# Late parts of w scaled and stored during the search, and a pause in the late loads

## The chip, the cores and the metric

One Trainium2 chip, one of its cores. The metric is the device time of one execution in microseconds (us), the median of several runs. "Span" is the part of an execution that the profile covers, from the first to the last instruction.

## The reference

`x` is 8192 x 128, `adj` is 8192 x 8192, all float32. Cut to what is computed:

```
def lap_mul(A, x):
    d = 1 / sqrt(sum(A, axis=-1))
    return d[:, None] * (A @ (d[:, None] * x))
h  = relu(layernorm(x))
z  = leaky_relu(lap_mul(adj, h) @ W1 + b1, 0.1)
d2 = max(|z_i|^2 + |z_j|^2 - 2 z_i.z_j, 0)
S  = exp(-sqrt(d2 + 1e-10) / 2), kept for the 4 nearest j of each i, else 0
out = x + (lap_mul(S + adj, h) @ W2 + b2)
```

The second `lap_mul` needs the degrees of `S + adj`, and these are known for a row only when its four nearest rows have been found. The kernel calls `w` the table h @ W2 with every row scaled by its second degree `deg2`.

## The kernel before, in words

`adj` lies transposed in memory in blocks of 128 x 2048 float32 (1 MB): 16 slabs of 512 output rows by 16 quads of 512 input rows. It is read three times. Tiles are 128 rows; there are 64. A "part" is 8 tiles of `w`, that is 2 quads; there are 8 parts.

1. Sweeps one and two (to about 1250 us) read `adj` twice, for the degrees and for z. h @ W2 is written to a table `hw2_table` in HBM.
2. The search, 64 tiles. For each tile TensorE forms the scores against all 8192 rows in six chunks, ScalarE copies each chunk out of PSUM into `rows[t % 2]` (line 738), and VectorE runs MAX8 (line 1012) and FIND_INDEX8 (line 1019) over 8192 scores. Every 8 tiles, `similarities` and `roots` on ScalarE and `sums2` and `degrees2` on VectorE turn the found scores into `kern` (the four weights of a row) and `deg2`, one or two tiles after the part is found.
3. Beside the search the third read of `adj` has begun. `EARLY_PARTS = 5` parts of `w` are loaded from `hw2_table` by SyncE (`load_hw2`), scaled by `deg2` on VectorE (`scale_w`, line 984), stored to `w_table` in HBM by ScalarE's DMA queue (line 701), split into high and low halves, and multiplied with 160 blocks of `adj`: ScalarE makes `a_hi` (line 717), GpSimd subtracts it to get `ring_lo` (line 537), TensorE multiplies (`product3`, lines 1202 to 1208). The sums of each part and slab go out to `partials`. The last four early blocks (`HELD`) are multiplied after the last chunk of the search.
4. The late stage: the last three parts (tiles 40 to 63, `w_late`) are multiplied in float32 with the last 96 blocks (`product_late`, line 1222), through a ring of 12 block buffers: eight new ones (`ring_more`, in the room of z) and the four of the search (`ring`). The first 12 late blocks take slabs 0 and 1: eight blocks with the quads of tiles 40 to 55, then four with tiles 56 to 63. From then on six blocks make a slab. `transposes` turns each finished slab (line 1245), four blocks after its last.
5. The gathers: GpSimd fetches the rows of `w_table` named by the search (`indirect_dma_start`, line 555), 16 DMAs a slab and 256 in all, into four buffers `gat`. ScalarE scales them by `kern` (line 790), VectorE adds them (`sum_near`, line 1039), and `output` (line 1049) adds the transposed product and stores.

Each engine runs its instructions in its written order, and waits on semaphores. What sets the order around the change:

- SyncE's queue, in the order of its program: block loads of the search; then it waits until FIND_INDEX8 of tile 62 is done (the table overlays `row0`, the score buffer of even tiles), loads all three late parts `w_late` in one DMA of 1.5 MB, and goes on with the late loads. The first eight late loads wait for the last score product, the next four for the last early products, all others for the late product that frees their slot.
- VectorE, on tile 63: MAX8, then `scale_w_late` over the 16 tiles 40 to 55, then FIND_INDEX8; then `sums2` and `degrees2` of part 7, then `scale_w_late` over tiles 56 to 63. In the final stage its order is `add_early(s + 1)` (line 1029, which needs the late products of slab s + 1 and its `part_in`), `sum_near(s)`, `output(s)`.
- ScalarE, after its last early block: waits for the 16 scaled tiles, stores them, saves the last two early groups (line 724; the second needs the last early product), then `similarities(7)` and `roots(7)`, the store of tiles 56 to 63, four loads of x, four loads of `part_in` from `partials`, and the scaling of the gathers.
- GpSimd: `ring_lo` for all early blocks, the adding DMAs of the last groups, four copies of b2 into `gat`, then it waits until all seven stores of `w` have landed (`w_stored`), and gathers.

Of the kernel before, what the change touches and what calls it, by code (L numbers as in the profile page):

```python
# [6 lines left out]
P = 128  # L7
N = 8192
D = 128
# [29 lines left out]
EARLY_BLOCKS = EARLY_PARTS * PART_QUADS * SLABS  # L39
EARLY_GROUPS = EARLY_PARTS * SLABS  # L40
EARLY_TILES = EARLY_PARTS * PART_TILES
RUNS = ((12, 22), (22, 33), (33, 43), (43, 54), (54, TILES))
HELD = 4
AHEAD = 3
# [8 lines left out]
def build(nc, x, at_blocks, w1, b1, w2, b2, out, w_table, hw2_table, partials):  # L53
# [75 lines left out]
    with ctx:  # L129
# [32 lines left out]
        hw1 = at(r3, "hw1", [P, TILES, D])  # L162
        y_lo = at(r3, "y_lo", [P, TILES, D], f32r)
        row0 = at(r3, "row0", [P, N])
        w_late = at(r3, "w_late", [P, TILES - EARLY_TILES, D])
        oT = [at(r3 + 12288 + 2048 * i, f"oT{i}", [P, SLAB]) for i in range(2)]
        GAT_BYTES = 4 * QT * ADDENDS * D
        outs = [at(r3 + 16384 + GAT_BYTES + 2048 * i, f"outs{i}", [P, QT, D]) for i in range(2)]
# [23 lines left out]
        w_part = [at(r7 + 8192 * i, f"w_part{i}", [P, PART_TILES, D]) for i in range(2)]  # L192
        w_part_lo = [at(r7 + 8192 * i, f"w_part_lo{i}", [P, PART_TILES, D], f32r) for i in range(2)]
        w_part_hi = [at(r7 + 8192 * i + 4096, f"w_part_hi{i}", [P, PART_TILES, D], f32r) for i in range(2)]
        near = at(r7, "near", [P, QT, D])
        v_all = sb("v_all", [P, TILES, 8])
        i_all = sb("i_all", [P, TILES, 8], u32)
# [61 lines left out]
        hw2_stored = sem("hw2_stored")  # L259
        hw2_loaded = [sem(f"hw2_loaded{i}") for i in range(2)]  # L260
        hw2_late_loaded = sem("hw2_late_loaded")
        folded = sem("folded")
        rowsum_ps = sem("rowsum_ps")
        rowsum_saved = sem("rowsum_saved")
# [130 lines left out]
        @block.sync  # L395
        def _(sp):
            sp.dma_start(xn[:, 0:PREP_TILES, :], x_tiles[:, 0:PREP_TILES, :]).then_inc(x_loaded, 16)
            sp.dma_start(w12[:, 0, :], w1).then_inc(small_loaded, 16)
            sp.dma_start(w12[:, 1, :], w2).then_inc(small_loaded, 16)
            sp.dma_start(b1c[:, :], b1.rearrange("(p a) -> p a", a=1)).then_inc(small_loaded, 16)  # L400
            sp.wait_ge(row0_clear, 1)
            sp.dma_start(b2row[0:1, :], b2.rearrange("(a d) -> a d", a=1)).then_inc(small_loaded, 16)

            def load(slab, q, slot):
                sp.dma_start(ring[:, slot, :], at_blocks[slab, q, :, :]).then_inc(block_loaded[slot], 16)


            for g in range(GROUPS):
                with sp.Fori(SPG * g, SPG * (g + 1)) as slab:
                    for pos in range(QUADS):  # L410

                        if pos < RING:
                            wait_alone(sp, added, slab * ADDS + (ADD_CREDIT + pos - 3))
                        else:
                            wait_alone(sp, added, slab * ADDS + (ADD_CREDIT + max(pos - RING, 1)))

                        if g and pos < RING:


                            later, later_before = (known(h) - mults_through(h, pos + QUADS - RING)  # L420
                                                   for h in (g, g - 1))
                            wait_alone(sp, multiplied, (slab - SPG * g) * (known(g) - later + later_before)
                                       + (MULT_CREDIT + mults_before(g) - later_before))
                        elif g and order1(g)[pos - RING][1]:
                            wait_alone(sp, multiplied, (slab - SPG * g) * known(g)
                                       + (MULT_CREDIT + mults_before(g) + mults_through(g, pos - RING)))
                        load(slab, order1(g)[pos][0], pos % RING)

            def slot_free(this):

                wait_alone(sp, halves, this[0] * HALVES + (HALF_CREDIT - HALVES * (RING - 1)))


            sp.wait_ge(added, ADD_CREDIT + SLABS * ADDS)
            for k, (slab, q) in enumerate(blocks2):
                if k < RING:

                    sp.wait_ge(multiplied, MULT_CREDIT + MULTS1 - known(GROUPS - 1)
                               + mults_through(GROUPS - 1, k + QUADS - RING))
                else:  # L440
                    sp.wait_ge(halves, (k - RING + 1) * HALVES + HALF_CREDIT)
                load(slab, q, k % RING)

            def load3(k):
                slab, q = blocks3[k]
                slot = slot3(k)
                if k < RING:
                    sp.wait_ge(halves, (READS2 - RING + k + 1) * HALVES + HALF_CREDIT)
                elif k < EARLY_BLOCKS:
                    sp.wait_ge(halves, products3(k - RING))  # L450
                elif late(k) < LATE_RING - RING:
                    sp.wait_ge(score_ps, TILES * NCHUNKS)
                elif late(k) < LATE_RING:
                    sp.wait_ge(halves, products3(EARLY_BLOCKS - RING + slot))
                else:
                    sp.wait_ge(late_done, late(k) - LATE_RING + 1)
                sp.dma_start(block3(k), at_blocks[slab, q, :, :]).then_inc(block_loaded[slot], 16)

            def load_hw2(part):
                sp.dma_start(w_part[part % 2][:, :, :], hw2_tiles[:, part_slice(part), :]).then_inc(hw2_loaded[part % 2], 16)  # L460

            def store_part(group):
                sp.wait_ge(part_saved, group + 1)
                sp.dma_start(partials[:, group * SLAB:(group + 1) * SLAB],
                             part_out[:, group % 2, :]).then_inc(part_stored[group % 2], 16)

            for k in range(RING):
                load3(k)
            sp.wait_ge(hw2_stored, 16 * PREPS)
            sp.wait_ge(sq_lo_made, SLABS)  # L470
            load_hw2(0)
            load_hw2(1)
            for k in range(RING, EARLY_BLOCKS):
                load3(k)
                done, i = divmod(k - RING, EARLY_BLOCKS // EARLY_PARTS)
                if i == 0 and 1 <= done < EARLY_PARTS - 1:
                    load_hw2(done + 1)
                group, i = divmod(k - 6, PART_QUADS)
                if i == PART_QUADS - 1 and 0 <= group < SLABS:
                    store_part(group)  # L480
            sp.wait_ge(row_free, TILES - 1)
            sp.dma_start(w_late[:, :, :], hw2_tiles[:, EARLY_TILES:TILES, :]).then_inc(hw2_late_loaded, 16)
            for k in range(EARLY_BLOCKS, READS3):
                load3(k)
            sp.wait_ge(w_stored, 16 * (EARLY_PARTS + 2))
            for i in range(2):
                sp.wait_ge(out_stored[i], 16 * (SLABS // 2))
# [74 lines left out]
        def _(act):  # L562
# [137 lines left out]
            def store_w(part):  # L700
                act.dma_start(w_tiles[:, part_slice(part), :], w_part[part % 2][:, :, :]).then_inc(w_stored, 16)

            def store_w_late(tiles):
                act.dma_start(w_tiles[:, tiles, :], w_late[:, tiles.start - EARLY_TILES:tiles.stop - EARLY_TILES, :]
                              ).then_inc(w_stored, 16)

            def w_high(part):
                act.wait_ge(w_made, part + 1)
                store_w(part)
# [16 lines left out]
            for t in range(TILES):  # L726
                if t >= 2:
                    act.wait_ge(row_free, t - 1)
                for part in range(PARTS - 1):
                    if t == (part + 1) * PART_TILES + 1:  # L730
                        similarities(part)
                    if t == (part + 1) * PART_TILES + 2:
                        roots(part)
                start = 0
                for c, size in enumerate(CHUNKS):
                    n = t * NCHUNKS + c
# [14 lines left out]

            for k in range(EARLY_BLOCKS - HELD, EARLY_BLOCKS):
                high_parts3(k)
            act.wait_ge(w_made, EARLY_PARTS + 1)
            store_w_late(slice(EARLY_TILES, TILES - PART_TILES))
            save_part(EARLY_GROUPS - 2)
            save_part(EARLY_GROUPS - 1)
            similarities(PARTS - 1)
# [13 lines left out]
                              ).then_inc(out_stored[slab % 2], 16)  # L772

            act.wait_ge(w_made, EARLY_PARTS + 2)
            store_w_late(slice(TILES - PART_TILES, TILES))
            for slab in range(GATS):
                load_x(slab)
            for i in range(2):
# [25 lines left out]
        def _(dve):  # L804
# [183 lines left out]
                dve.wait_ge(hw2_loaded[part % 2], 16 * (part // 2 + 1))  # L988
                scale(w_part[part % 2][:, :, :], part_slice(part))

            def scale_w_late(tiles):
                dve.wait_ge(hw2_late_loaded, 16)
                scale(w_late[:, tiles.start - EARLY_TILES:tiles.stop - EARLY_TILES, :], tiles)

            def low_w(part):
                dve.wait_ge(w_hi_made, part + 1)
                dve.wait_ge(w_stored, 16 * (part + 1))
# [4 lines left out]
            for t in range(TILES):  # L1002
# [5 lines left out]
                for part in range(EARLY_PARTS):  # L1008
                    if t == RUNS[part][0] - 2:
                        scale_w(part)  # L1010
                dve.wait_ge(score_saved, (t + 1) * NCHUNKS)
                nc.vector.max(v_all[:, t, :], rows[t % 2][:, :]).then_inc(max_found, 1)  # L1012
                for part in range(EARLY_PARTS):
                    if t == RUNS[part][0] - 2:
                        low_w(part)
                if t == TILES - 1:
                    scale_w_late(slice(EARLY_TILES, TILES - PART_TILES))
                dve.wait_ge(max_found, t + 1)
                nc.vector.max_index(i_all[:, t, :], v_all[:, t, :], rows[t % 2][:, :]).then_inc(row_free, 1)  # L1019
            sums2(PARTS - 1)  # L1020
            degrees2(PARTS - 1)
            scale_w_late(slice(TILES - PART_TILES, TILES))

            def add_early(slab):
                dve.wait_ge(late_done, late(final3[slab]) + 1)
# [37 lines left out]
        def _(pe):  # L1063
# [148 lines left out]
            def product_late(k):  # L1212
# [6 lines left out]
                    pe.wait_ge(oT_made, slab - 3)  # L1219
                arrived3(pe, k)  # L1220
                for c in range(QT):
                    ins = nc.tensor.matmul(bank(slab % 4), w_late[:, q * QT + c - EARLY_TILES, :],  # L1222
                                           block3(k)[:, c * SLAB:(c + 1) * SLAB], start=first and c == 0,
                                           stop=last and c == QT - 1)
                ins.then_inc(late_done, 1)
# [52 lines left out]
```

## Time and profile before

| | us |
|---|---|
| three runs | 3038.57, 3043.3, 3047.37 |
| median | 3043.3 |
| the profiled execution | 3036.76 |
| its span | 3034.7 |

| engine | busy us | share of the span |
|---|---|---|
| TensorE (PE) | 2662.1 | 88% |
| VectorE (DVE) | 2368.5 | 78% |
| ScalarE (ACT) | 1383.7 | 46% |
| GpSimd (POOL) | 1093.1 | 36% |

The profiled execution is 6.5 us shorter than the median, and 2.1 us of it lie around its span. Over the span the granted TensorE clock was 0.952 of full speed. In the timeline a row gives the start, the duration, the engine, the line, what is written from what, a count, and in brackets how long the engine had been idle and what ended that. SPq and ACTq are the DMA issues of SyncE and ScalarE.

### The profile page before, as it was taken

To read this page: it belongs to the slowest core of one execution; us is meant where nothing else is said; L and a number is where in the kernel's file an instruction comes from. 1 tells how busy PE (TensorE), PEld (TensorE's weight loads), DVE (VectorE), ACT (ScalarE), POOL (GpSimd) and SP (SyncE) were. 2 spreads that over 40 slices of the span, in tenths; PEclk is the share of its full clock that TensorE was granted. 3 is DMA by queue.
4 is the path that set the end of the run, shared out by engine and by line. 5 is a ranking of instruction groups with operands and counts; after the bars stand their busy time and mean duration, and the time that the engine had idled before them with its cause. 6 is when DMAs were issued, how large, how long until landed. Compare 5 with 4: busy or idle time off the path is not lost.

```text
span 3034.7 us, 28028 instructions
## 1 busy us (share of the span) xinstructions
PE 2662.1 (88%) x10050; PEld 1699.2 (56%) x10050; DVE 2368.5 (78%) x1189; ACT 1383.7 (46%) x1615; POOL 1093.1 (36%) x677
## 2 busy tenths in 40 slices
PE   1344677899999999888999999999999999889995
PEld 1221223344677777555677777777777777534442
DVE  7988888777989999799978888877888888803333
ACT  2220000000577777545666666766667666402122
POOL 0000000000000000000666666777766666537776
PEclk8577899999999999999999999999999999999998
DMA  9999999999898988200444554555554544799992
GB/s 357 362 365 370 359 385 381 350 350 332 333 348 342 351 323 311 98 0 2 133 167 170 171 156 156 171 169 163 177 156 155 161 148 154 271 349 371 388 382 86
DMA packets 158554, 756.77 MB, mean 249 GB/s; under 512 B 17121, under 2 KB 55266, under 8 KB 74466
## 3 DMA queue, kind: packets, MB, share of 16 engines
q1 hardware_dynamic: 103714, 697.48, 60.9%
q0 software_dynamic: 17408, 33.57, 5.1%
q10 hardware_dynamic: 37312, 24.12, 2.6%
q8 instruction: 75, 1.23, 0.2%
q14 instruction: 45, 0.37, 0.0%
HBM read 721.55 MB, written 33.55 MB: 249 GB/s over the span
## 4 chain that ended last, share of the span: by engine, by line
PE 55%; DVE 17%; DMA 12%; POOL 8%; issue 5%; ACT 1%; SPq 0%; DVEq 0%; POOLq 0%; ACTq 0%
DMA ring<-at_blocks 10%; POOL gat L555 8%; PE psum L1087 8%; PE psum L1176 7%; PE psum L1177 6%; PE psum L1180 6%; PE psum L1202 6%; PE psum L1203 5%; PE psum L1208 5%; DVE ring_lo L899 3%; DVE i_all L1019 3%; PE psum L1183 3%; DVE v_all L1012 3%; DVE acc L868 3%; PE psum L1127 3%
## 5 line engine op out<-in xcount | busy, mean ns | idle before, releaser
L537 POOL TENSOR_TENSOR ring_lo<-ring,a_hi 128x1024 fp32r<-128x1024 f32 x320 | 768.6, 2433 | 598.2 <-ACT a_hi L717 598.2
L738 ACT ACTIVATE row<-psum,nsq_col 128x1536 f32<-128x1536 f32 (+1 forms) x384 | 536.2, 1399 | 475.0 <-PE psum L1183 439.3
L1012 DVE MAX8 v_all<-row 128x8 f32<-128x8192 f32 x64 | 556.2, 8691 | 214.3 <-ACT row L738 214.3
L868 DVE TENSOR_TENSOR acc<-acc,ring 128x2048 f32<-128x2048 f32 x224 | 513.9, 2294 | 84.1 <-DMA ring<-at_blocks 78.8
L1019 DVE FIND_INDEX8 i_all<-v_all,row 128x8 uint32<-128x8192 f32 x64 | 555.8, 8684 | 0.0
L1087 PE MATMUL psum<-ring,hw 128*128 128x512 f32 x896 | 439.6, 647 | 119.8 <-DMA ring<-at_blocks 119.6
L518 POOL TENSOR_TENSOR diag<-ident,deg 128x512 f32<-128x512 f32 x16 | 25.6, 1598 | 1192.2 <-PE psum L1155 1112.0
L1176 PE MATMUL psum<-z_hi 128*128 128x512 f32 x1024 | 428.4, 418 | 27.2 <-ACT row L738 25.2
L1177 PE MATMUL psum<-z_lo,z_hi 128*128 128x512 f32 x1024 | 404.9, 395 | 0.0
L1087 PEld LDWEIGHTS psum<-ring,hw 128*128 128x128 f32 x896 | 180.1, 207 | 368.8 <-issue 281.4
L899 DVE TENSOR_TENSOR ring_lo<-ring,a_hi 128x1024 fp32r<-128x1024 f32 x288 | 344.6, 1249 | 22.5 <-ACT a_hi L640 20.7
L717 ACT ACTIVATE a_hi<-ring 128x1024 fp32r<-128x1024 f32 x320 | 319.9, 1048 | 6.8 <-PE psum L1208 6.4
L640 ACT ACTIVATE a_hi<-ring 128x1024 fp32r<-128x1024 f32 x288 | 285.5, 1050 | 67.0 <-DMA ring<-at_blocks 60.3
L1180 PE MATMUL psum<-z_hi,z_lo 128*128 128x512 f32 x1024 | 298.3, 393 | 0.0
L555 POOL DMA_INDIRECT gat<-w_table,i_all x256 | 243.6, 952 | 125.0 <-issue 77.7
L1202 PE MATMUL psum<-a_hi,w_part_hi 128*128 128x512 f32 x640 | 268.0, 419 | 2.2 <-ACT a_hi L717 2.2
L1176 PEld LDWEIGHTS psum<-z_hi 128*128 128x128 f32 x1024 | 193.3, 189 | 114.1 <-issue 48.9
L1203 PE MATMUL psum<-a_hi,w_part_lo 128*128 128x512 f32 x640 | 252.4, 394 | 0.0
L1039 DVE TENSOR_REDUCE near<-gat 128x512 f32<-128x3072 f32 x16 | 86.8, 5425 | 200.0 <-ACT gat L790 200.0
L1121 PE MATMUL psum<-a_hi,y_hi 128*128 128x512 f32 x576 | 234.1, 406 | 5.3 <-ACT a_hi L640 3.1
L1222 PE MATMUL psum<-ring_more,w_late 128*128 128x512 f32 x512 | 226.1, 600 | 1.4 <-DVE w_late L984 1.4
L1122 PE MATMUL psum<-a_hi,y_lo 128*128 128x512 f32 x576 | 225.5, 392 | 0.0
(118 smaller groups left out, 2825.1 us busy)
## 6 DMA issues: line engine op xcount, KB each, us to landing
ring<-at_blocks SPq DMA_DIRECT2D x592, 1024.0 KB, 5.3
ring_more<-at_blocks SPq DMA_DIRECT2D x64, 1024.0 KB, 8.1
partials<-part_out POOLq DMA_DIRECT2D x64, 256.0 KB, 4.9
hw_table<-hw_out ACTq DMA_DIRECT2D x4, 1024.0 KB, 8.6
partials<-part_out SPq DMA_DIRECT2D x16, 256.0 KB, 5.6
gat<-x ACTq DMA_DIRECT2D x16, 256.0 KB, 13.6
part_in<-partials ACTq DMA_DIRECT2D x16, 256.0 KB, 14.0
gat<-w_table,i_all POOLq DMA_INDIRECT x256, 5.6
```

Of the source, the lines that this page charges most:

```text
L537: nc.gpsimd.tensor_tensor(ring_lo[:, k % RING, here], block[:, here], high3(k, hf).bitcast(f32), ALU.subtract).then_inc(pool_lo_made, 1)
L555: nc.gpsimd.indirect_dma_start(gat[slab % GATS][:, c, k, :], None, w_table[:, :], bass.IndirectOffsetOnAxis(ap=i_all[:, slab * QT + c, k:k ...
L738: nc.scalar.activation(rows[t % 2][:, start * SLAB:(start + size) * SLAB], bank(GROUP_BANKS * (n % 2), size), ACT.Identity, scale=2.0, bia ...
L868: nc.vector.tensor_tensor(acc[:, :], acc[:, :], ring[:, pos % RING, :], ALU.add).then_inc(added, 1)
L899: nc.vector.tensor_tensor(ring_lo[:, this[2], here], ring[:, this[2], here], a_hi[:, (HALVES * this[2] + hf) % HIGHS, :].bitcast(f32), ALU ...
L1012: nc.vector.max(v_all[:, t, :], rows[t % 2][:, :]).then_inc(max_found, 1)
L1019: nc.vector.max_index(i_all[:, t, :], v_all[:, t, :], rows[t % 2][:, :]).then_inc(row_free, 1)
L1087: ins = nc.tensor.matmul(dst, hw1[:, q * QT + c, :], ring[:, slot, c * SLAB:(c + 1) * SLAB], start=first and c == 0, stop=last and c == QT ...
L1176: nc.tensor.matmul(dst, z_hi[:, here], z_hi[:, cols], start=True, stop=False)
L1177: nc.tensor.matmul(dst, z_hi[:, here], z_lo[:, cols], start=False, stop=False)
L1180: nc.tensor.matmul(bank(GROUP_BANKS * (n % 2) + j - start), z_lo[:, here], z_hi[:, cols], start=False, stop=False)
L1202: nc.tensor.matmul(dst, v_hi[:, t, :], cols, start=first and hf == 0 and c == 0, stop=False)
```

## The change

- The buffer `w_late` is cut in two. Tiles 40 to 55 get a buffer of 16 tiles in the room of `w_part[1]` (free once the products of part 3 are done); tiles 56 to 63 get `w_last` where `w_late` began.
- Tiles 40 to 55 are loaded by SyncE when the first block of part 4 has been multiplied, scaled by VectorE ahead of MAX8 of tile 59, and stored by ScalarE at the start of tile 61. Their scaling on tile 63 and their store after the search are gone.
- Tiles 56 to 63 are loaded where all three parts were (0.5 MB), and scaled and stored as before.
- SyncE issues the first eight late loads as before, and ahead of the ninth it waits until all seven stores of `w` have landed.

```diff
+LAST_TILE = TILES - PART_TILES
-        w_late = at(r3, "w_late", [P, TILES - EARLY_TILES, D])
+        w_last = at(r3, "w_last", [P, PART_TILES, D])
+        w_late = at(r7 + 8192, "w_late", [P, 2 * PART_TILES, D])
...
 SyncE
+                if i == 0 and done == EARLY_PARTS - 1:
+                    sp.dma_start(w_late[:, :, :], hw2_tiles[:, EARLY_TILES:LAST_TILE, :]).then_inc(hw2_late_loaded, 16)
...
             sp.wait_ge(row_free, TILES - 1)
-            sp.dma_start(w_late[:, :, :], hw2_tiles[:, EARLY_TILES:TILES, :]).then_inc(hw2_late_loaded, 16)
+            sp.dma_start(w_last[:, :, :], hw2_tiles[:, LAST_TILE:TILES, :]).then_inc(hw2_last_loaded, 16)
             for k in range(EARLY_BLOCKS, READS3):
+                if late(k) == LATE_RING - RING:
+                    sp.wait_ge(w_stored, 16 * (EARLY_PARTS + 2))
                 load3(k)
...
 ScalarE, in the loop over tiles
+                if t == LAST_TILE + 5:
+                    act.wait_ge(w_made, EARLY_PARTS + 1)
+                    act.dma_start(w_tiles[:, EARLY_TILES:LAST_TILE, :], w_late[:, :, :]).then_inc(w_stored, 16)
...
 ScalarE, after the last early blocks
-            act.wait_ge(w_made, EARLY_PARTS + 1)
-            store_w_late(slice(EARLY_TILES, TILES - PART_TILES))
             save_part(EARLY_GROUPS - 2)
...
             act.wait_ge(w_made, EARLY_PARTS + 2)
-            store_w_late(slice(TILES - PART_TILES, TILES))
+            act.dma_start(w_tiles[:, LAST_TILE:TILES, :], w_last[:, :, :]).then_inc(w_stored, 16)
...
 VectorE, in the loop over tiles
+                if t == LAST_TILE + 3:
+                    dve.wait_ge(hw2_late_loaded, 16)
+                    scale(w_late[:, :, :], slice(EARLY_TILES, LAST_TILE))
                 dve.wait_ge(score_saved, (t + 1) * NCHUNKS)
                 nc.vector.max(v_all[:, t, :], rows[t % 2][:, :]).then_inc(max_found, 1)
...
-                if t == TILES - 1:
-                    scale_w_late(slice(EARLY_TILES, TILES - PART_TILES))
                 dve.wait_ge(max_found, t + 1)
...
-            scale_w_late(slice(TILES - PART_TILES, TILES))
+            dve.wait_ge(hw2_last_loaded, 16)
+            scale(w_last[:, :, :], slice(LAST_TILE, TILES))
...
 TensorE, product_late
+                    t = q * QT + c
+                    w = w_late[:, t - EARLY_TILES, :] if t < LAST_TILE else w_last[:, t - LAST_TILE, :]
```

## Rows read from the trace of the kernel before

**Rows 1.** The chain that ended last: start us, duration us, what held it.

```profile
2654.12 43.24 DMA w_table<-w_late
2697.63 1.08 POOL gat L555
```

**Rows 2.** Timeline of GpSimd: its last ring_lo, its b2 copies, its last gather.

```profile
2631.83 5.35 POOL L537 TENSOR_TENSOR ring_lo<-ring,a_hi 128x1024 fp32r<-128x1024 f32 x2
2648.08 2.27 POOL L547 COPY gat<-b2all 128x512 f32<-128x512 f32 x4 [5.57 <-DVE i_all L1019]
3018.03 0.95 POOL L555 DMA_INDIRECT gat<-w_table,i_all  x1 [0.30 <-issue]
```

**Rows 3.** Timeline of TensorE, last early product to last late products.

```profile
2637.24 0.73 PE L1208 MATMUL psum<-ring_lo,w_part_hi 128*128 128x512 f32 x2 [0.66 <-POOL ring_lo L537]
2639.40 29.43 PE L1222 MATMUL psum<-ring_more,w_late 128*128 128x512 f32 x64 [1.43 <-DVE w_late L984]
...
2702.04 2.08 PE L1245 MATMUL psum<-ident,oT 128*128 128x128 f32 x8 [12.61 <-DVE oT L1029]
2703.91 9.02 PE L1222 MATMUL psum<-ring_more,w_late 128*128 128x512 f32 x16
...
2734.26 1.05 PE L1245 MATMUL psum<-ident,oT 128*128 128x128 f32 x8
...
2777.24 1.05 PE L1245 MATMUL psum<-ident,oT 128*128 128x128 f32 x8
...
2993.07 7.03 PE L1222 MATMUL psum<-ring,w_late 128*128 128x512 f32 x16
```

**Rows 4.** Timeline of ScalarE and its DMA issues, end of the search.

```profile
2639.84 1.09 ACT L724 ACTIVATE part_out<-psum 128x512 f32<-128x512 f32 x2 [11.02 <-DVE w_late L984]
2648.05 0.23 ACT L689 ACTIVATE kern<-v_all 128x32 f32<-128x32 f32 x1 [7.12 <-DVE i_all L1019]
...
2662.48 34.09 ACTq L762 DMA_DIRECT2D gat<-x  x4
```

**Rows 5.** Timeline of VectorE: end of the search, then its last work.

```profile
2624.28 15.06 DVE L984 TENSOR_TENSOR w_late<-w_late,deg 128x2048 f32<-128x2048 f32 x1
...
2639.33 8.68 DVE L1019 FIND_INDEX8 i_all<-v_all,row 128x8 uint32<-128x8192 f32 x1
...
3000.14 0.69 DVE L1029 TENSOR_TENSOR oT<-psum,part_in 128x512 f32<-128x512 f32 x1 [8.31 <-PE psum L1222]
3005.25 5.33 DVE L1039 TENSOR_REDUCE near<-gat 128x512 f32<-128x3072 f32 x1 [4.42 <-ACT gat L790]
...
3030.81 1.12 DVE L1049 SCALAR_TENSOR_TENSOR outs<-psum,deg,near 128x128 f32<-128x128 f32 x4
```

**Rows 6.** DMA issues: what, queue, count, KB each, median us to landing.

```profile
w_table<-w_part ACTq DMA_DIRECT2D x5, 512.0 KB, 3.6
```

**Rows 7.** SyncE's first eight late loads in its timeline.

```profile
2614.51 8.24 SPq L457 DMA_DIRECT2D ring_more<-at_blocks  x8
```

**Rows 8.** Busy time by stretch: us PE, PEld, DVE, ACT, POOL; clock, DMA share, GB/s.

```profile
2614.00:2639.00 25.00, 15.28 (x51) 9.65 (x50) 23.33 (x2) 9.34 (x10) 20.52 (x10) 0.93 1.00 358
2654.00:2669.00 15.00, 15.00 (x36) 6.66 (x35) 0.09 (x1) 0.00 (x0) 0.00 (x0) 1.00 1.02 420
2774.00:2817.00 43.00, 43.00 (x113) 20.05 (x113) 14.87 (x13) 9.56 (x32) 32.43 (x35) 1.00 1.02 382
```

**Rows 9.** Landing of the 61 block loads issued from 2731 to 2946 us.

```profile
DMA to landing us min/median/max: 5.3/8.0/9.6
```

**Rows 10.** Around tile 59: MAX8, GpSimd; early scalings (ns); MAX8 over all tiles.

```profile
2528.94 8.69 DVE L1012 MAX8 v_all<-row 128x8 f32<-128x8192 f32 x1 [4.68 <-ACT row L738]
...
2523.80 4.73 POOL L537 TENSOR_TENSOR ring_lo<-ring,a_hi 128x1024 fp32r<-128x1024 f32 x2 [2.33 <-ACT a_hi L717]
...
L984 DVE TENSOR_TENSOR w_part<-w_part,deg x5: 1210/1607/3331, 1438.8 to 2371.7; 128x1024 f32<-128x1024 f32 x5
...
L1012 DVE MAX8 v_all<-row 128x8 f32<-128x8192 f32 x64 | 556.2, 8691 | 214.3 <-ACT row L738 214.3
```

More of the change, by code:

```diff
@@ L261, in build @@
         hw2_late_loaded = sem("hw2_late_loaded")
+        hw2_last_loaded = sem("hw2_last_loaded")
         folded = sem("folded")
@@ L701, in store_w @@
                 act.dma_start(w_tiles[:, part_slice(part), :], w_part[part % 2][:, :, :]).then_inc(w_stored, 16)
-            def store_w_late(tiles):
-                act.dma_start(w_tiles[:, tiles, :], w_late[:, tiles.start - EARLY_TILES:tiles.stop - EARLY_TILES, :]
-                              ).then_inc(w_stored, 16)
             def w_high(part):
@@ L989, in scale_w @@
                 scale(w_part[part % 2][:, :, :], part_slice(part))
-            def scale_w_late(tiles):
-                dve.wait_ge(hw2_late_loaded, 16)
-                scale(w_late[:, tiles.start - EARLY_TILES:tiles.stop - EARLY_TILES, :], tiles)
             def low_w(part):
@@ L1221, in product_late @@
                 for c in range(QT):
-                    ins = nc.tensor.matmul(bank(slab % 4), w_late[:, q * QT + c - EARLY_TILES, :],
+                    t = q * QT + c
+                    w = w_late[:, t - EARLY_TILES, :] if t < LAST_TILE else w_last[:, t - LAST_TILE, :]
+                    ins = nc.tensor.matmul(bank(slab % 4), w,
                                            block3(k)[:, c * SLAB:(c + 1) * SLAB], start=first and c == 0,
```

## The prediction

> **What bounds the kernel now.** I read the chain of waits first, then the timelines of the engines from the end of the search on. The chain's tail is one store and the gathers: the last part of w is issued to w_table at 2654.12, lands 43.24 us later, and only then does GpSimd issue its first gather at 2697.63 [rows 1]. Its last gather goes out at 3018.03 [rows 2]. So 256 gathers take 320.4 us, 1.26 us each, and 16.7 us after the last issue the span (3034.7) ends. The five early stores of the same size landed in 3.6 us [rows 6]; this one goes out while late block loads fill the queues (420 GB/s, DMA share 1.02 from 2654 to 2669) [rows 8]; the four x loads behind it take 34.09 us to issue [rows 4].
>
> TensorE runs close behind. It starts the late products at 2639.40 and ends them at 2993.07 + 7.03 = 3000.10 [rows 3]. It is full in the steady stretch (43.00 of 43.00 us busy) [rows 8] and takes 2777.24 - 2734.26 = 42.98 us for two slabs, 3.58 us a block with its transposes; it stood still once, 12.61 us, for oT, whose part_in loads are queued behind that same store [rows 3, 4]. So the tail has two chains, the gathers and TensorE's 96 blocks, and the second has to be priced as well.
>
> **The change part by part.**
>
> *Scale of 16 tiles taken off tile 63.* It held VectorE 15.06 us between MAX8 and FIND_INDEX8 [rows 5]. FIND_INDEX8 (8.68 us) now starts at about 2624.4 and ends at 2633.1. That doesn't give 15 us: ScalarE must first save the last early group, and TensorE's last early product ends at 2637.24 + 0.73 = 2637.97 [rows 3], held by GpSimd's ring_lo until 2637.18 [rows 2], which the edit doesn't touch. Two saves took 1.09 us [rows 4], so the second ends at 2638.6, and the kern steps start there instead of 2648.05 [rows 4]: 9.4 us earlier. From kern to the store's issue it was 2654.12 - 2648.05 = 6.07 us [rows 1, 4], and it comes at 2644.7 now. GpSimd's b2 copies (2.27 us, rows 2) now fall at about 2641 to 2643, beside VectorE's small steps and its scale of 1.2 us [rows 10]; this costs between 0 and 2.3 us, and I take 0, since it is on the chain with slack.
>
> *The store without loads in front.* The eight loads issued from 2614.51 [rows 7] are 8.4 MB. At the 358 GB/s of that stretch [rows 8] they take 23.4 us, to 2638; the pause keeps anything from following. So at 2644.7 the queues are empty. The landing lies between the 3.6 us of rows 6 and the 43.24 of rows 1; I take 3.6, the same transfer without a backlog. w is stored at 2648.3, against 2697.4. The gathers start 49.3 us earlier, their last issue is at 2968.7, and this chain would end the span at 2968.7 + 16.7 = 2985.4. The x and part_in loads go out in the quiet gap as well.
>
> *TensorE.* It needs w_late at once and w_last from its ninth block on. w_late is ready since tile 59, so the wait of 1.43 us goes and it starts at 2638.0 [rows 3]. The stall of 12.61 us for oT goes, since part_in is there by about 2655 and slab 0 is wanted around 2688. With the stall goes what followed it at a lower clock: 2.08 against 1.05 us for transposes and 9.02 against 7.03 for 16 matmuls [rows 3], 3.0 us. Sum: 1.43 + 12.61 + 3.02 = 17.1, and the last product ends at 2983.0.
>
> *The pause.* SyncE waits ahead of the ninth late load, with all later loads behind it, and TensorE waits for them. The first eight blocks last 29.3 us [rows 3], to 2667.3. Loads resume at 2648.3; with landings of 5.3 to 9.6 us [rows 9] the ninth block is there by 2658, 9 us ahead. Seven are issued at once (four ring buffers, and three freed by then), a backlog at least as long as any the gathers met before. In the steady stretch the DMAs moved 382 GB/s [rows 8] with landings of 8.0 us where a block isn't used for some 39 us (eleven blocks on), so they kept up with blocks and gathers together; without gathers they reached 420. I take no stall; the bound above is in the rivals.
>
> *Added in the search.* One 1 MB load on SyncE, five tiles before its use; one store issue on ScalarE at tile 61; one scale ahead of MAX8 of tile 59. The scale is twice an early one, 2 x 1.21 = 2.4 us of work, in a gap of 4.68 us, but GpSimd is in a pair of ring_lo until 2523.80 + 4.73 = 2528.53 [rows 10]. On tile 63 the scale lasted until GpSimd's last ring_lo had ended at 2637.18, and 2.2 us more [rows 2, 5]; so here it would end at about 2530.9, 2 us after MAX8's start now. MAX8 has waited 214.3 us for scores over 64 tiles, 3.3 us a tile [rows 10], and the score buffers are double, so 2 us are made up within a tile. The five early scales took 1.2 to 3.3 us [rows 10]. Bounds: 0 to 6 us (rival D); I take 0.
>
> The Trainium skill ("SBUF — State Buffer", Who interferes with whom) says that a VectorE instruction with two SBUF inputs and a GpSimd instruction that reads SBUF exclude each other for one whole instruction. Waiting for one ring_lo of 2.4 us, the scale on tile 63 would have taken 4.9 us, not 15.06; this trace shows it waiting through back-to-back instructions. By the page the scale of tile 59 would end at about 2528.6 and delay nothing; the sum is the same either way.
>
> *End.* After 2983.0 VectorE's own work remains: add_early 0.69, two sum_near of 5.33, two outputs of 1.12, about 0.3 of gaps, and 2.77 us from the last output to the span's end (3034.7 - 3030.81 - 1.12) [rows 5], 16.7 us together. The gathers of slab 15 would be scaled by 2977, so they no longer wait. The span ends at 2983.0 + 16.7 = 2999.7, by TensorE and not by the gathers (2985.4).
>
> Gain: 3034.7 - 2999.7 = 35.0 us. Against the profiled execution 3036.76 - 35.0 = 3001.8; against the median of the runs 3043.3 - 35.0 = 3008.3. Of the 49 us by which the gathers advance, 14 should be lost to TensorE.
>
> **The rivals.**
>
> *A. The catch-up loads crowd the gathers or the blocks.* Seven block loads are issued at 2648.3, just when the gathers begin; before, the gathers began while TensorE stood still. ScalarE's four x loads needed 34.09 us to issue into such a backlog [rows 4]. If GpSimd's issues are held as long, the gather chain ends at 2985.4 + 34 = 3019.4, a gain of 15; half of it gives 3002, a gain of 32. Against it: 382 GB/s with landings of 8 us. For it: DMA share 1.02 leaves no visible idle time. Price: 3010 to 3028 in the median, about 3018.
>
> The Trainium skill ("DMA: Bandwidth & Descriptors", Queues, rings and completion order) says that each DMA engine takes queues in turn, a packet at a time. By that a store of small packets beside large ones is slowed but not kept out, and the gathers are slowed by the backlog in the same way; 43.24 us for 0.5 MB [rows 1] fits the first.
>
> *B. The loads starve TensorE (the other side).* The pause leaves the DMAs idle from 2638 to 2648, and TensorE's lead falls from 12 blocks to about 5. If afterwards blocks arrive slower than TensorE takes them, each of 87 intervals from 2654 on costs. The kernel is over 0.3% slower when the last block lands after 3023.7, that is from (3023.7 - 2653.6) / 87 = 4.25 us a block, 247 GB/s beside gathers. At 4.4 us the span would end at 3056, 22 us later than before; median 3065. Against it: in the same mix the trace shows 3.58 us a block [rows 3].
>
> The Trainium skill (same page, Specifications) gives 358 GB/s as the HBM limit of a core. By that the blocks would get about 268 GB/s, 3.9 us each, and the median would be an estimated 3022; rows 8 show 382 and 420, so I don't use it.
>
> *C. The store lands late all the same* (writes to HBM are slow for another reason than the loads). With 43.24 us it lands at 2687.9; TensorE has no block from 2667.3 to about 2696 and ends at 3015 (3 us of lower clock with it), the span at 3031.4: gain 3, no change. Against it: 3.6 us for five such stores.
>
> *D. The change doesn't hide the scale in the search.* If the scale of tile 59 takes 15 us as on tile 63, MAX8 is 10.4 us late, of which gap and double buffer take about half; the search ends up to 6 us later: 3014. GpSimd's pairs have pauses of 2.3 us there [rows 10], which speaks against.
>
> **How the numbers follow.** Forecast 0.60, A 0.20, D 0.08, C 0.06, B 0.06. The time is the likeliest's, 3008. Its own range is 3000 to 3014 (the runs of before lie 5 below and 4 above their median); the range goes up to 3026 for most of A. Within 0.3% (9 us) is what a measurement can't tell from no change. Faster: forecast, A and D, 0.88; same: C, 0.06; slower: B, 0.06.
>
> **What would show it.** FIND_INDEX8 of tile 63 right behind MAX8; kern steps at about 2639; the store of w_last landing in 4 us; the first gather at about 2648 and the last before 2975; TensorE's late products from 2638 without a stall for oT, without a wait for a block at 2667, ending near 2983; near of slab 15 waiting for VectorE's own order and no longer for ScalarE. Wrong if TensorE shows waits on block loads, if gather issues are spaced by more than 1.26 us, or if MAX8 of tile 63 starts later than now (2624.28 - 8.69 = 2615.6).

## The result and the profile after

| | before | changed |
|---|---|---|
| runs | 5 | 5 |
| median us | 3040.72 | 3018.1 |
| lowest, highest | 3038.57, 3047.37 | 3013.7, 3024.51 |
| profiled execution, its span | 3036.76, 3034.7 | 3021.77, 3019.8 |

The ratio is 0.992, 95% interval 0.9905 to 0.9935: the change makes the kernel faster by 22.6 us between the medians. The forecast was 35.0 us and 3008, reckoned from the 3043.3 of the three runs of before known then; two more runs brought that median to 3040.72, and 35.0 off it would be 3005.7.

The two profiled executions differ by only 14.9 us of span, since they were already apart before the search, where the kernels are the same. The last z_lo of the second sweep, from the timelines of VectorE, before and changed:

```profile
1240.26 0.69 DVE L943 TENSOR_TENSOR z_lo<-z_slab,z_hi 128x512 fp32r<-128x512 f32 x1
```

```profile
1250.64 0.69 DVE L947 TENSOR_TENSOR z_lo<-z_slab,z_hi 128x512 fp32r<-128x512 f32 x1
```

So traces are compared from a common point: the end of TensorE's last early product, 2637.97 before [rows 3] and 2647.11 + 0.73 = 2647.84 in the changed kernel. From there to the end of the span is called the **tail**: 396.7 us before, 372.0 changed, 24.8 less. The forecast was 361.7.

The end of the search and the start of the late stage in the changed kernel, timeline of VectorE (start, duration, what, idle before it):

```profile
2625.53 8.69 DVE L1015 MAX8 v_all<-row 128x8 f32<-128x8192 f32 x1 [3.87 <-ACT row L744]
2634.25 0.09 DVE L1020 MATCH_VALUE_LOAD i_all<-v_all,row 128x8 f32 x1
2634.33 8.69 DVE L1020 FIND_INDEX8 i_all<-v_all,row 128x8 uint32<-128x8192 f32 x1
```

FIND_INDEX8 now follows MAX8 at once, where 15.06 us lay between [rows 5]. The timeline of ScalarE and its DMA issues:

```profile
2649.99 0.60 ACT L727 ACTIVATE part_out<-psum 128x512 f32<-128x512 f32 x1 [9.57 <-DMA partials<-part_out]
2650.49 0.22 ACT L696 ACTIVATE kern<-v_all 128x32 f32<-128x32 f32 x1
...
2656.72 0.37 ACTq L779 DMA_DIRECT2D w_table<-w_last  x1
2657.12 3.16 ACTq L766 DMA_DIRECT2D gat<-x  x4
2660.37 4.63 ACTq L770 DMA_DIRECT2D part_in<-partials  x4
```

The kern steps start 2.7 us after the last early product, where it was 10.1 [rows 4]. The store's issue takes 0.37 us. The gathers, from the timeline of GpSimd:

```profile
2660.60 1.08 POOL L562 DMA_INDIRECT gat<-w_table,i_all  x1 [6.59 <-DMA w_table<-w_last]
...
2981.06 0.95 POOL L562 DMA_INDIRECT gat<-w_table,i_all  x1 [0.30 <-issue]
```

The first gather comes 12.8 us after the last early product instead of 59.7 [rows 1], and 256 of them still take 320.5 us. They end long before the kernel does. The timeline of TensorE shows who is last now:

```profile
2647.67 27.63 PE L1226 MATMUL psum<-ring_more,w_late 128*128 128x512 f32 x64
...
2695.74 1.05 PE L1249 MATMUL psum<-ident,oT 128*128 128x128 f32 x8
...
2879.59 1.16 PE L1249 MATMUL psum<-ident,oT 128*128 128x128 f32 x8 [3.99 <-DVE oT L1031]
2880.59 8.73 PE L1226 MATMUL psum<-ring_more,w_last 128*128 128x512 f32 x16
...
2907.41 1.40 PE L1249 MATMUL psum<-ident,oT 128*128 128x128 f32 x8 [4.36 <-DVE oT L1031]
2908.60 8.52 PE L1226 MATMUL psum<-ring,w_last 128*128 128x512 f32 x16
...
2996.06 7.03 PE L1226 MATMUL psum<-ring,w_last 128*128 128x512 f32 x16
```

The stall of 12.61 us [rows 3] is gone, and nothing waits for a block load. But two stalls have come that weren't there, 3.99 and 4.36 us, late in the stage, both for an oT. After the last product VectorE goes through its own work without a wait, 3003.09 to 3019.8, 16.7 us:

```profile
3003.14 0.69 DVE L1031 TENSOR_TENSOR oT<-psum,part_in 128x512 f32<-128x512 f32 x1 [14.25 <-PE psum L1226]
3003.74 5.35 DVE L1041 TENSOR_REDUCE near<-gat 128x512 f32<-128x3072 f32 x1
...
3010.44 5.33 DVE L1041 TENSOR_REDUCE near<-gat 128x512 f32<-128x3072 f32 x1
3015.85 1.13 DVE L1051 SCALAR_TENSOR_TENSOR outs<-psum,deg,near 128x128 f32<-128x128 f32 x4
```

**Where the stalls come from.** `oT` is a slab's late product plus its early sums `part_in`, added by VectorE (`add_early`); TensorE transposes it. So TensorE needs an oT in time, and VectorE a part_in. The DMA issues of 2786 to 2829 us in the changed kernel (what, queue, count, KB each, median us to landing):

```profile
ring_more<-at_blocks SPq DMA_DIRECT2D x8, 1024.0 KB, 22.0
ring<-at_blocks SPq DMA_DIRECT2D x4, 1024.0 KB, 21.5
gat<-w_table,i_all POOLq DMA_INDIRECT x35, 5.8
part_in<-partials ACTq DMA_DIRECT2D x2, 256.0 KB, 44.0
out<-outs ACTq DMA_DIRECT2D x2, 256.0 KB, 42.4
gat<-x ACTq DMA_DIRECT2D x2, 256.0 KB, 53.6
```

Block loads landed in 8.0 us before [rows 9], and ScalarE's out, x and part_in in 9.1, 14.6 and 17.9 us (medians from 2731 to 2946 us). After the pause they take 28.6 us (2661 to 2700), then 26.7, 24.1, 22.0, 18.8, and 10.0 only when TensorE has stood still. It is ScalarE's queue, though, that pays: its loads of x and part_in and its stores of out land after 42 to 54 us, and even their issue holds ScalarE up, most of them for 11 to 16 us where it was 0.4 to 1.0 before:

```profile
2807.82 12.17 ACTq L770 DMA_DIRECT2D part_in<-partials  x1
...
2863.98 15.13 ACTq L775 DMA_DIRECT2D out<-outs  x1
```

The part_in issued at 2834.34 landed 44.4 us later, at 2878.7; VectorE's oT of that slab starts at 2878.85, and TensorE's transposes at 2879.59, the first stall. The part_in issued at 2860.86 landed 45.7 us later, at 2906.6; its oT starts at 2906.66, and the second stall ends at 2907.41. The two oT before them also start within 0.1 us of their part_in's landing (2823.41 and 2851.12). VectorE waits for out stores as well, 20.1 us in all, but after each such wait it is idle for another 15 us until the next part_in has landed, so those waits are not what delays the oT.

The queue table of the changed kernel's page (packets, MB, share of the DMA engines):

```profile
q1 hardware_dynamic: 104498, 697.48, 61.3%
q0 software_dynamic: 17408, 33.57, 4.9%
q10 hardware_dynamic: 37312, 24.12, 2.6%
```

q1 has SyncE's transfers (697 MB, 6.7 KB a packet), q10 ScalarE's, at 646 bytes a packet. The Trainium skill ("DMA: Bandwidth & Descriptors", Queues, rings and completion order) lets each DMA engine take the queues in turn by packets, so that a queue of small packets beside a full queue of large ones moves few bytes a turn. The landings agree with that, and so do the packets. From 2743 to 2786 us the queues moved, before and then changed:

```profile
q1 hardware_dynamic: 1719, 12.51, 76.2%
...
q10 hardware_dynamic: 2400, 1.57, 11.4%
```

```profile
q1 hardware_dynamic: 1872, 13.63, 79.6%
...
q10 hardware_dynamic: 1878, 1.13, 8.7%
```

Before, ScalarE's queue moved more packets than SyncE's, 2400 in the time of two slabs. With both queues behind, the two moved the same number, 1872 and 1878 here, 1858 and 1849 in the next 43 us, 1868 and 1868 in the one after, and within 0.5% of each other in the jammed stretches of e2, e3 and e6 too. So ScalarE's queue got some 1870 of the 2400 packets that it needs for two slabs, and fell further behind with each slab (a slab's oT comes every 26 to 28 us instead of 21.5) until SyncE's backlog had gone. What smaller or larger packets would do was not tested by itself, nor was moving part_in to another queue. GpSimd's gathers (q0, 1.9 KB a packet over the span, with the adding DMAs that share the queue) landed in 5.8 us all the while.

### The profile page after: what moved, and what is told of

It reads as the page before. It is cut to its first block and busy times, and to the rows that moved or that the text cites. A ratio compares the mean times of both kernels' runs of the same rounds, so it can differ in the third digit from the quotient of the medians.

```text
span 3019.8 us, 28030 instructions
## 1 busy us (share of the span) xinstructions
PE 2671.4 (88%) x10050; PEld 1703.7 (56%) x10050; DVE 2361.8 (78%) x1189; ACT 1385.0 (46%) x1615; POOL 1094.6 (36%) x677
## 5 line engine op out<-in xcount | busy, mean ns | idle before, releaser
L1178 PE MATMUL psum<-z_hi 128*128 128x512 f32 x1024 | 429.4, 419 | 24.8 <-ACT row L744 22.8
L1182 PEld LDWEIGHTS psum<-z_hi,z_lo 128*128 128x128 f32 x1024 | 194.6, 190 | 42.8
L1179 PEld LDWEIGHTS psum<-z_lo,z_hi 128*128 128x128 f32 x1024 | 194.9, 190 | 34.7
```

The lines of the kernel that those rows point to most:

```text
L1178: nc.tensor.matmul(dst, z_hi[:, here], z_hi[:, cols], start=True, stop=False)
L1179: nc.tensor.matmul(dst, z_hi[:, here], z_lo[:, cols], start=False, stop=False)
L1182: nc.tensor.matmul(bank(GROUP_BANKS * (n % 2) + j - start), z_lo[:, here], z_hi[:, cols], start=False, stop=False)
```

## The experiments

Each ran at least four times, on the same chip as the kernel before it is compared with. The gain is the difference of medians; the tail is read from the trace and is free of what the sweeps before it did.

| kernel | median us | before us | ratio, 95% interval | tail us |
|---|---|---|---|---|
| changed | 3018.1 | 3040.72 | 0.992, 0.9905 to 0.9935 | 372.0 |
| e1 no pause | 3024.66 | 3043.03 | 0.9935, 0.992 to 0.995 | 375.5 |
| e2 pause alone | 3027.15 | 3043.03 | 0.9949, 0.9931 to 0.9968 | 379.2 |
| e3 pause at the 13th | 3007.86 | 3043.03 | 0.9885, 0.9871 to 0.9899 | 359.7 |
| e4 depth eight | 3009.11 | 3043.03 | 0.9882, 0.9867 to 0.9896 | 359.7 |
| e5 fewer small loads | 3010.29 | 3043.4 | 0.9898, 0.9881 to 0.9916 | 359.7 |
| e6 kern first | 3016.45 | 3043.4 | 0.9898, 0.9882 to 0.9913 | 364.8 |
| e7 combined | 2998.65 | 3043.4 | 0.9845, 0.9831 to 0.9858 | 348.9 |
| e8 depth eight, last order | 3008.75 | 3043.4 | 0.9885, 0.987 to 0.99 | 353.0 |

**e1 and e2: each part alone.** e1 is the changed kernel without its pause:

```diff
-                if late(k) == LATE_RING - RING:
-                    sp.wait_ge(w_stored, 16 * (EARLY_PARTS + 2))
```

> The change without its pause. Measure in the trace: the tail, from the end of TensorE's last early product to the end of the span; before 3034.7 - 2638.0 = 396.7 us, the changed kernel 3019.8 - 2647.8 = 372.0. Theory (the pause is what pays): kern steps start some 8 us earlier than in the kernel before, but the store of the last part still lands about 40 us after its issue behind twelve block loads, the first gather comes 7 to 10 us earlier against the last early product, tail 387 to 390, gain 7 to 10 us. Rival (taking the 15 us scale off tile 63 is what pays, and the pause little): tail at most 378, gain 19 or more.

Measured: gain 18.4 us, tail 375.5 (2645.64 to 3021.1). The tail is under the rival's 378, the gain a little under its 19. The theory that the pause is what pays falls, and so does its price of the landing. The store was issued at 2654.46 and landed 24.7 us later, not 40: the 1 MB store and 1 MB of the load that were in front of it before are gone, which may be why, but no run takes these away alone. TensorE set the end here, and it had its stall:

```profile
2706.72 2.07 PE L1247 MATMUL psum<-ident,oT 128*128 128x128 f32 x8 [13.02 <-DVE oT L1029]
```

e2 is the kernel before with the same two lines added.

> The kernel before with the pause alone: the two late scales and stores stay where they were, SyncE waits for all stores of w ahead of the ninth late load. Theory: the last store is issued about 16 us after the last early product and lands in 4 to 6 us; loads resume 3 to 4 us later than in the changed kernel, with 8 block loads at once; TensorE gets its ninth block just in time or up to 3 us late. The backlog is as long as in the changed kernel, so the waits for out stores and the stalls of TensorE come too, somewhat more of them: tail 373 to 380, gain 16 to 23 us. Rival (move and pause each give half): tail 384, gain 12.

Measured: gain 15.9 us, tail 379.2 (2653.12 to 3032.3), the tail inside what was expected and the gain a hair under it. The last store landed in 3.6 us, its first gather came 20.0 us after the last early product; the stalls came and were three, 2.24, 4.21 and 4.02 us. Alone the parts take 21.3 and 17.5 us off the tail, together 24.8: they do not add up, since each frees the gathers and then TensorE's chain sets the end. What the pause adds over e1 is the removed stall of 13.0 us and the lower clock behind it, less the two new stalls.

**e3: the pause four loads later.**

```diff
-                if late(k) == LATE_RING - RING:
+                if late(k) == LATE_RING:
```

> The changed kernel with the pause four loads later, ahead of the thirteenth late load: loads nine to twelve go out as the last early products free their buffers. Theory (the backlog of seven loads keeps ScalarE's small transfers waiting until TensorE stalls): only about three loads are piled up at the end of the pause, block landings are back at 8 to 10 us within some 40 us, out stores land in under 20 us, VectorE never waits for one, TensorE has no stall of 4 us; tail 360 to 363, gain 32 to 36 us. The last store lands 4 to 9 us after issue, since the loads in front are nearly done. Rival (blocks, gathers and the rest together ask more than the DMAs carry, whatever the lead): landings stay at 20 us and more, the same stalls, tail 370 to 374. Rival 2 (four more loads in front hold the store up as before): it lands 15 us or more after issue, tail over 372.

Measured: gain 35.2 us, tail 359.7 (2646.43 to 3006.1). TensorE has no stall but the last one of 0.78 us that every version has. The store took some 8 us (issued 2655.48, first gather 2663.71), as the theory had it, and the rivals fall: the same mix of blocks and gathers flows. Two items were wrong. Block landings took until 2829 us to be back at 8 to 10 us, not some 40 us. And small transfers were slow here too (from 2743 to 2786 out in 37.4 and x in 47.9 us), and VectorE waited for out stores:

```profile
DVE outs L1051 <- DMA out<-outs: 17.6, 5, 6.0
```

(From the list of waits, 2640 to 3000 us: total, times, longest.) So waiting for an out store does not by itself reach TensorE; block landings were back at 8.1 us from 2829 on, and the jam cleared before its lateness had come through to the transposes.

**e4: a shorter lead.** Every late load from the ninth on also waits for the product eight blocks before, so three loads instead of seven go out at the end of the pause.

```diff
+LATE_DEPTH = 8
...
                 elif late(k) < LATE_RING:
                     sp.wait_ge(halves, products3(EARLY_BLOCKS - RING + slot))
+                    sp.wait_ge(late_done, late(k) - LATE_DEPTH + 1)
                 else:
-                    sp.wait_ge(late_done, late(k) - LATE_RING + 1)
+                    sp.wait_ge(late_done, late(k) - LATE_DEPTH + 1)
```

> The changed kernel with every late load from the ninth on waiting until the product eight blocks before it is done, where it was twelve: at most eight blocks are loading or waiting for use. The pause stays ahead of the ninth. Theory (backlog): three loads instead of seven go out at the end of the pause, landings fall to 8 to 10 us at once, out stores land in under 20 us, no stall of TensorE; tail 360 to 363, gain 32 to 36 us. Rival (the DMAs can't carry the mix, and the lead of twelve is what still feeds TensorE): TensorE waits for at_blocks, tail over 375.

Measured: gain 33.9 us, tail 359.7 (2650.49 to 3010.2), no stall, VectorE waits for no out store. TensorE never waited for a block with a lead of eight. Block landings fell more slowly than expected, 17.7 us, then 12.6, 9.7 and 8.3, and the small transfers with them (out 28.1 us from 2786 to 2829, where under 20 was expected).

**e5: the same backlog with less in ScalarE's queue.** x and part_in are loaded for the first four slabs only, and their data used again; the loads of the other 12 slabs are left out, and VectorE's waits for them with them; `out` is wrong from the fifth slab on.

```diff
-                    if slab - 1 + GATS < SLABS:
-                        act.wait_ge(near_made, slab)
-                        load_x(slab - 1 + GATS)
-                        act.wait_ge(oT_made, slab)
-                        load_part(slab - 1 + GATS)
```

> The changed kernel without ScalarE's loads of x and part_in for slabs 4 to 15 (the first four slabs' data are used again; out is left wrong for the rest): 24 DMAs of 256 KB in small packets less, the pause and its seven piled-up block loads stay. Theory (the backlog of block loads jams ScalarE's queue of small-packet transfers, and TensorE stalls by way of the out store that comes late in it): block landings still start at 25 us and more, but out stores land in under 20 us, VectorE waits for none, TensorE doesn't stall; tail 360 to 362 us (changed kernel 372.0). Rival (the backlog of blocks delays TensorE by itself): block landings as before and stalls as before, tail 370 to 373. These loads are 6.3 MB, so blocks catch up a little sooner as well.

Measured: tail 359.7 (2643.37 to 3003.1), no stall. The DMA issues from 2743 to 2786 us:

```profile
ring_more<-at_blocks SPq DMA_DIRECT2D x8, 1024.0 KB, 17.1
ring<-at_blocks SPq DMA_DIRECT2D x4, 1024.0 KB, 18.4
...
out<-outs ACTq DMA_DIRECT2D x2, 256.0 KB, 16.5
```

Block loads still took 29.4 us to land from 2661 to 2700 and 17.1 here, but out lands in 16.5 us where it took 36.5. TensorE wasn't touched by late blocks, as it has a lead of twelve; it was touched by ScalarE's queue. These loads are also 6.3 MB less for the DMAs, but the block landings show that much of the backlog was there. As part_in is among what was left out, this run doesn't tell the part_in path from the out path that the theory named; the landing times above do, and they show part_in.

**e6: kern steps ahead of the saves.**

```diff
-            save_part(EARLY_GROUPS - 2)
-            save_part(EARLY_GROUPS - 1)
             similarities(PARTS - 1)
             roots(PARTS - 1)
+            act.wait_ge(w_made, EARLY_PARTS + 2)
+            act.dma_start(w_tiles[:, LAST_TILE:TILES, :], w_last[:, :, :]).then_inc(w_stored, 16)
+            save_part(EARLY_GROUPS - 2)
+            save_part(EARLY_GROUPS - 1)
```

> The changed kernel with ScalarE doing similarities(7), roots(7) and the store of tiles 56 to 63 ahead of the saves of the last two early groups, so kern steps start behind FIND_INDEX8 of tile 63. Theory: kern steps 7 us earlier against the last early product, the store 7 us earlier too (if the DMAs are quiet by then; loads are through at about the same time, so it may take 4 to 8 us), the pause ends 4 to 7 us sooner, two block loads fewer pile up, fewer waits for out stores: tail 364 to 370. Rival (TensorE's stalls come from something that the length of the pause doesn't set): tail 372 as in the changed kernel, since the gathers are not on the path.

Measured: gain 27.0 us, tail 364.8 (2651.19 to 3016.0). Kern steps began 4.8 us before the last early product ended, the first gather came 7.5 us after it instead of 12.8, and two stalls of 3.05 and 1.57 us were left of 3.99 and 4.36. A shorter pause piles up less.

**e7 and e8: what is left behind TensorE.** With the stalls gone TensorE's last product sets the end, and VectorE's 16.7 us after it count in full. e8 is e4 with sum_near(14) and output(14) ahead of add_early(15). e7 is e4 with e6's order, and with both sum_near(14) and sum_near(15) ahead of add_early(15):

```diff
-                if slab + 1 < SLABS:
+                if slab + 2 < SLABS:
                     add_early(slab + 1)
                 sum_near(slab)
+                if slab + 1 == SLABS:
+                    add_early(slab)
                 output(slab)
```

> Depth eight with VectorE's last order changed alone: sum_near(14) and output(14) ahead of add_early(15), sum_near(15) after it. Theory (TensorE's last product sets the end, and what VectorE does after it counts in full): 6.6 us less after it, tail 353 to 354, gain 39 to 42. Rival (the gathers set the end already): tail 358 to 360 as with depth eight alone.

> Depth eight (the earlier experiment), the kern steps first, and VectorE's last order changed: sum_near(14), output(14), sum_near(15), then add_early(15), output(15). Theory: TensorE has no stall; the gathers' last issue is 7 us earlier, so that sum_near(15) is done before TensorE's last product, and after that product only add_early, transposes, output and the store remain, 6 to 7 us instead of 16.7: tail 349 to 352, gain 43 to 47 us. Rival (the gathers, now level with TensorE, set the end): tail 354 to 358.

Measured: e8 tail 353.0 (2650.71 to 3003.7), as expected, 6.7 us under e4. The gain of 34.7 us is not the 39 expected, and hardly above e4's 33.9: the medians don't show what the trace shows, and with four runs each, that stays open. e7 tail 348.9 (2652.93 to 3001.8), at the edge of what was expected, and gain 44.8 us, as expected; that is 22 us more than the changed kernel's 22.6, and the fastest version of all. The end of e7 in the timeline of VectorE:

```profile
2990.36 5.44 DVE L1043 TENSOR_REDUCE near<-gat 128x512 f32<-128x3072 f32 x1
2995.97 0.69 DVE L1033 TENSOR_TENSOR oT<-psum,part_in 128x512 f32<-128x512 f32 x1 [0.17 <-PE psum L1230]
2997.92 1.13 DVE L1053 SCALAR_TENSOR_TENSOR outs<-psum,deg,near 128x128 f32<-128x128 f32 x4 [1.25 <-PE psum L1253]
```

The last sum_near is done 0.1 us before TensorE's last product (2988.90 + 7.03 = 2995.93); only the sum, the transposes, the output and its store follow.

## Why the prediction was right or wrong, point by point

- **Which chain ends last: right.** It named TensorE's 96 blocks rather than the gathers, and 16.7 us of VectorE's work behind them; measured 16.7. Reading only the chain of waits would have given the 47 us by which the gathers advanced.
- **The search is not lengthened: right,** and rival D falls. MAX8 of tile 63 came 9.9 us later in this execution, but z_lo had been 10.4 us later before the search began.
- **The scale on tile 59: right in sum, the row misread.** It ended at 2538.20, which is 2528.3 on the clock of the trace before (9.86 us off), and not at 2530.9. The timelines of VectorE and GpSimd:

```profile
2534.03 4.17 DVE L988 TENSOR_TENSOR w_late<-w_late,deg 128x2048 f32<-128x2048 f32 x1
```

```profile
2533.66 11.54 POOL L544 TENSOR_TENSOR ring_lo<-ring,a_hi 128x1024 fp32r<-128x1024 f32 x4 [2.34 <-ACT a_hi L720]
```

  It waited for one ring_lo of 2.4 us and not for both, and GpSimd's next ones were 2 us late in turn (11.54 us for four, against 2 x 4.73 [rows 10]). That is the time the Trainium skill's rule gave ("SBUF — State Buffer", Who interferes with whom), 2528.6; the long wait on tile 63 [rows 5] remains an exception that no run here explains.
- **Kern steps at once behind the second save: 2.0 us short.** The step took only the saves' 1.09 us. The second save also waits for an earlier adding DMA on partials (9.57 us idle before it), a wait that the scale's 11.02 us had covered [rows 4].
- **The store in 3.6 us: right,** and 3.6 in e2 as well; without the pause it is 24.7. Rival C falls.
- **The x and part_in loads in the quiet gap: half right.** x was issued in 3.16 us instead of 34.09 [rows 4]; part_in came 0.03 us after the loads had resumed and landed after some 27 us, at 2687, in time for the transposes at 2695.7 and no more. The forecast had 2655.
- **The stall of 12.61 us and the lower clock behind it: gone, as forecast** (17.1 us in all).
- **The pause doesn't starve TensorE: right.** There is no wait for a block, and 395 to 398 GB/s were moved from 2700 to 2872, over the 382 of rows 8. Rival B falls, and with it the HBM limit of 358 GB/s from the Trainium skill ("DMA: Bandwidth & Descriptors", Specifications), by which I had put blocks at 3.9 us; e4 needs a lead of only eight.
- **"I take no stall" of the pause: the step that failed.** The price was in rival A, and the cause as well (seven loads at once, slow small transfers), but its victim was wrong: I had the gathers held up in GpSimd's queue, and they kept to 1.26 us. The step took it that DMAs that had moved 382 GB/s with landings of 8.0 us would take the backlog too; at 395 to 398 GB/s they worked it off over more than 200 us, at the expense of ScalarE's queue. What broke was the path from ScalarE's queue by part_in to oT and the transposes. It cost 3.99 + 4.36 us of stalls and some 3.6 us of lower clock after them (8.73 and 8.52 us for 16 matmuls against 7.03, 1.16 and 1.40 for the transposes against 1.05; the granted clock was 0.81 from 2880 to 2889 and from 2903 to 2912, and 1.00 before the first stall), less 1.8 us that the first 64 matmuls won (27.63 against 29.43, rows 3; before, the clock was 0.84 from 2639 to 2650): 10.2 us. That is what the tail misses: 372.0 against 361.7. e3, e4 and e5 take the stalls away in three ways, and all three come to 359.7, 2 us under the forecast.
- **The size.** Of 35.0 us, 22.6 came in the medians and 24.8 in the tail. A was given 0.20; since its mechanism stood in the rows (DMA share 1.02, x issues of 34.09 us in a backlog), it should have been the likelier case. That its price, about 3018, is the median measured is luck: it was worked out from gathers that are held up, and none was.

## What to carry to other kernels

- A pause that clears the queues for one urgent transfer is paid back later: everything held up goes out at once, and where the DMAs have little to spare the backlog lasts (here over 200 us, with 397 GB/s moved against 382 in the kernel before). Hold back as little as possible (four loads later here) or cap what is in flight; both gave 11 to 13 us more than the pause as written.
- After a backlog, look first for small transfers on another engine's queue that a tight path needs, not at the large loads themselves, which have their ring of buffers to live on.
- When the critical chain is cut, price the second chain in full, and then what an engine does by its written order after that chain's last instruction: here 16.7 us, of which a changed order and earlier gathers took 10.8 off the tail.

## What the runs showed of the hardware that was not expected

- With block loads landing in 22 us, ScalarE's 256 KB transfers landed in 42 to 54 us, and one issue held ScalarE for 11 to 16 us against 0.4 to 1.0 before, while GpSimd's gathers stayed at 5.8 us to land and 1.26 us apart.
- Two queues that were both behind, one with packets of about 7 KB and one of about 0.6 KB, moved equal numbers of packets (1872 and 1878 in 43 us), and so very unequal bytes (13.63 and 1.13 MB).
- A load queue that was behind caught up slowly: landings went from 28.6 us to 18.8 in some 200 us at 385 to 398 GB/s.
- The same 16-tile scale of VectorE beside GpSimd's subtractions took 4.17 us on tile 59 and 15.06 us on tile 63 (15.04 in e2); why it was not let in between the back-to-back ones there stays open.
